# Attention on eight cores: query and key slots placed by one on-chip transfer each, and rows of maxima by small transfers

**Trace summary.** One profiled execution on the slowest core, in us unless ns is written; L12 is line 12 of the kernel. 1 busy time (PEld: TensorE's weight loads), 2 busy tenths in 40 slices (PEclk: granted clock), 3 DMA queues, 4 the chain that ended last, 5 costly groups with the idle time before them and its releaser, 6 DMA issues.

```text
span 112.7 us, 3982 instructions; the slowest of 8 cores (110.3 to 112.7 us)
## 1 busy us (share of the span) xinstructions
PE 94.2 (84%) x1646; PEld 55.9 (50%) x1646; DVE 70.3 (62%) x148; ACT 62.7 (56%) x132; POOL 29.7 (26%) x70
## 2 busy tenths in 40 slices
PE   5999689999999558998898876677869999999460
PEld 2346255586766336675453444343334474677340
DVE  0584959968639459378899889898792116013431
ACT  4208893375664345556986585977774446364000
POOL 7903964977020200014100200112000007400211
PEclk9999999999999975599999999975555899999985
DMA  2789997084323884300000000000000000100000
GB/s 64 168 179 215 178 253 216 31 196 141 84 100 112 239 195 125 145 28 3 6 0 6 0 6 0 0 6 0 0 0 6 0 9 0 45 7 6 0 23 23
DMA packets 9259, 7.93 MB, mean 70 GB/s; under 512 B 1998, under 2 KB 8110, under 8 KB 9242
## 3 DMA queue, kind: packets, MB, share of 16 engines
q1 hardware_dynamic: 8954, 7.62, 26.4%
q10 hardware_dynamic: 288, 0.07, 0.3%
HBM read 5.06 MB, written 2.62 MB: 68 GB/s over the span
## 4 chain that ended last, share of the span: by engine, by line
PE 56%; ACT 12%; issue 8%; DMA 6%; DVE 5%; POOL 5%; SPq 4%; POOLq 1%; ACTq 0%; DVEq 0%
PE ps L803 15%; PE ps L771 12%; ACT pr L960 9%; PE ps L596 7%; DMA qs<-q_scr 6%; PE ps L704 6%; POOL xn L504 3%; DVE hm L1065 2%; PE ps L784 2%; PE ps L812 2%; PE ps L649 2%; PE ps L818 2%; PE ps L624 2%; SPq L445 1%; SPq L458 1%
## 5 line engine op out<-in xcount | busy, mean ns | idle before, releaser
L960 ACT ACTIVATE pr<-ps 128x512 f32<-128x512 f32 (+3 forms) x80 | 40.1, 552 | 19.5 <-PE ps L784 12.2
L1065 DVE TENSOR_REDUCE hm<-ps 128x2 f32<-128x1024 f32 (+3 forms) x32 | 31.6, 1022 | 6.6 <-PE ps L704 5.0
L771 PE MATMUL ps<-qs,kb 51*64 51x128 bf16 (+3 forms) x432 | 18.6, 268 | 6.6 <-ACT pr L960 6.6
L803 PE MATMUL ps<-pr,v 128*9 128x128 f32 (+3 forms) x432 | 19.3, 318 | 0.3 <-ACT pr L960 0.3
L771 PEld LDWEIGHTS ps<-qs,kb 51*64 51x64 bf16 x432 | 10.2, 115 | 18.0 <-ACT pr L960 9.1
L1065 DVE TENSOR_REDUCE negm<-ps 128x2 f32<-128x1024 f32 (+3 forms) x16 | 12.5, 822 | 5.8 <-PE ps L711 5.7
L704 PE MATMUL ps<-kb,qs 51*64 51x512 bf16 (+3 forms) x128 | 12.9, 407 | 1.8 <-issue 1.1
L803 PEld LDWEIGHTS ps<-pr,v 128*9 128x9 f32 x432 | 10.1, 91 | 6.8 <-issue 1.3
L704 PE MATMUL ps<-kprod,qm 64*64 64x512 f32 (+3 forms) x128 | 11.1, 439 | 0.5 <-issue 0.5
L567 POOL CAST mcut<-negm 128x8 bf16<-128x8 f32 (+1 forms) x8 | 1.5, 188 | 31.3 <-DVE negm L1070 23.5
L596 PE MATMUL ps<-warm 128*128 128x512 bf16 x24 | 8.1, 511 | 1.2 <-DVE warm L1031 1.2
(11 more groups left out here) (123 smaller groups left out, 128.0 us busy)
## 6 DMA issues: line engine op xcount, KB each, us to landing
k_scr<-kparts SPq DMA_DIRECT2D x2, 384.0 KB, 3.8
kb<-k_scr SPq DMA_DIRECT2D x2, 288.0 KB
rope<-in_rope SPq DMA_DIRECT2D x2, 256.0 KB, 6.2
rope<-in_rope SPq DMA_DIRECT2D x1, 512.0 KB, 6.9
q_scr<-qparts SPq DMA_DIRECT2D x4, 128.0 KB, 3.6
k_scr<-kparts SPq DMA_DIRECT2D x2, 256.0 KB, 3.3
kb<-k_scr SPq DMA_DIRECT2D x2, 192.0 KB
late<-in_late SPq DMA_DIRECT2D x1, 320.0 KB, 4.0
```

The source lines that it names most:

```text
L771: last[c] = pe.matmul(ps[QB * kh:QB * (kh + 1), banks[c], col:col + w], keys, qs[R * c:R * c + ROWS, half, 2 * g + e, at:at + w], start=(c ...
L803: mm = pe.matmul(ps[VQ * i:VQ * i + VC, PV_BANK, at:at + w], v[:, kt, c * PAIRS + 2 * g + e, :], pr[:, n % PR, c, col:col + w], start=(kt ...
L960: act.activation(pr[:, u % PR, c, 0:w], ps[:, S_BANK[S_AT["s", u, c] % S_RING], 0:w], ACT.Exp, scale=SCALE).then_inc(exp_done, 1)
L1065: ins = dve.tensor_reduce(to[:, :, x - xs[0]], ps[:, bank:bank + 2, col:col + n], AX_X, ALU.max, negate=True)
```

**Starting point.**

| | before |
|---|---|
| time, median of 3 runs (lowest to highest) | 115.42 us (115.37 to 117.0) |
| the profiled execution: time / span of its slowest core | 114.6 us / 112.7 us |
| spans of the 8 cores | 110.3 to 112.7 us |
| busy: TensorE / VectorE / ScalarE / GpSimd | 94.2 / 70.3 / 62.7 / 29.7 us |
| DMA moved | 7.93 MB, 9259 packets |

**Computes.**

```python
n = layernorm(x)                                  # x: 4 x 1024 x 128, f32
q, k, v = heads(n @ qkv_w + qkv_b)                # 16 heads of 8 dimensions
q, k = rotary(q), rotary(k)
s = where(causal_mask, -inf, (q @ k.T) * 8**-0.5)
x = x + merge(softmax(s) @ v) @ out_w + out_b
x = x + real(ifft(fft(layernorm(x)) @ w)) + bias
```

**Patch.** The slots of a half are copied from `kparts`/`qparts` into `kb`/`qs` by one transfer on chip for each slot, for all heads (24 transfers); DRAM and the selection matmuls are gone. The stack has now 64 rows for a side, zeroed by GpSimd where nothing lies, with a head-major layout: row 8d holds ones (`kb`) or, for d = 0, 2, 4, 6, a cut of the maximum (`qs`; the fourth cut is zero), rows 8d+2 to 8d+7 the slots. Maxima's rows of batches 1 to 7 go from one copy out of PSUM (`stage`) by two small transfers into `qs`; those of batches 0 and 8 are copied into `mrow` and added by matmuls of ones. The order lists are new, `s` units can carry zero matmuls (`s7.2` has two), warm-ups are 14 + 3 + 10 and not 22 + 2, the early loads have another order, two of four late rows of the layer norm are on ScalarE, and one of two early copies out of PSUM and two pairs of `qm` heads are on VectorE.

```diff
-DIRECT = (0, 1, 2, 3, 4, 5, 6, 7, 8,)
+DIRECT = (0, 8,)
-WARM_UPS = (22, 2)
+WARM_UPS = (14, 3, 10)
...
+        def k_rows(half, n):
+            return kb[FIRST_SLOT + n:P:STEP, half].rearrange("r j t -> r (j t)"), kparts[:, half, K_PART[n]]
+        def q_rows(half, n):
+            return qs[FIRST_SLOT + n:P:STEP, half].rearrange("r j t -> r (j t)"), qparts[:, half, Q_PART[n]]
+        def stack_wait(engine, half):
+            engine.wait_ge(q_in[half], 16 * SLOTS)
+            for h in range(half + 1):
+                engine.wait_ge(k_in[h], 16 * SLOTS)
+            engine.wait_ge(rows_set, 16)
...
             def load_rows(sp, b):
                 sp.wait_ge(staged[b], 1)
-                stack_wait(sp, BATCHES[b][1], BATCHES[b][0])
-                for c in range(SIDES):
-                    for e in range(2):
-                        sp.dma_start(row_places(b, c)[:, e, :], stage[PARTS * n * c:PARTS * n * (c + 1), b, e * QB:(e + 1) * QB]).then_inc(rows_in[b], 16)
+                for e in range(2):
+                    sp.dma_start(qs[0:P:2 * STEP, half, 2 * g + e, at:at + len(xs) * QB],
+                                 stage[0:SIDES * CUTS * len(xs), b, e * QB:(e + 1) * QB]).then_inc(rows_in[b], 16)
...
             def send_q(half, a):
                 sp.wait_ge((q_part0, q_part1, q_part2)[a], half + 1)
-                for slots in Q_SLOTS[a]:
-                    sp.dma_start(*q_out_rows(half, a, slots)).then_inc(q_sent[half], 16)
+                for n in range(SLOTS):
+                    if Q_PART[n] == a:
+                        sp.dma_start(*q_rows(half, n)).then_inc(q_in[half], 16)
...
             send_q(0, 0)
+            load_tables()
+            send_k(0, 0)
             send_q(0, 1)
-            send_k(0, 0)
             send_q(0, 2)
             send_k(0, 1)
+            send_q(1, 0)
             send_k(0, 2)
             send_k(1, 0)
-            send_q(1, 0)
             send_k(1, 1)
+            send_k(1, 2)
             send_q(1, 1)
-            send_k(1, 2)
+            load_rows(sp, 1)
             send_q(1, 2)
-            fetch(0, 0)
-            fetch(1, 0)
-            load_tables()
-            fetch(1, 1)
+            load_rows(sp, 2)
...
+            pool.memset(qs[:].rearrange("r h j t -> r (h j t)").bitcast(F32), 0.0).then_inc(qs_zeroed, 1)
+            pool.memset(kb[:].rearrange("r h j t -> r (h j t)").bitcast(F32), 0.0).then_inc(kb_zeroed, 1)
...
-            def select(u):
...
-            def turned_scores(n):
+            def turned_scores(n, zeros):
...
-                banks = [s_wait(pe, S_AT["s", n, c]) for c in range(SIDES)]
+                banks = [s_wait(pe, S_AT["s", n, 0])]
+                keep_warm(zeros, banks[0])
+                banks.append(s_wait(pe, S_AT["s", n, 1]))
...
+                if b in DIRECT:
+                    for e, kt, x, w, col in pieces:
+                        at = (x - xs[0]) * QB
+                        for c in range(SIDES):
+                            for kh in range(2):
+                                last[c] = pe.matmul(ps[QB * kh:QB * (kh + 1), banks[c], col:col + w], ones[R * c:R * c + PARTS, :],
+                                                    mrow[R * c:R * c + PARTS, e, at:at + w], start=False, stop=True, skip_group_check=True)
```

More of the change, by code:

```diff
@@ L37 @@
 ROWS = PART0 + SLOTS * HD
[L38 to L41, removed]
 SEL_ROWS = ROWS
-assert ROWS <= R
+STEP = HD
+FIRST_SLOT = STEP - SLOTS
+CUTS = PARTS + 1
+assert FIRST_SLOT > 0 and 2 * CUTS == HD and HD * STEP == R
 VC = HD + 1
@@ L174, in build @@
         jm = sb("jm", [P, JM])
-        sel = sb("sel", [P, 2 * PARTS * SEL_COLS + SEL_PAD], BF16)
-        kones = sb("kones", [P, 1])
+        ones = sb("ones", [P, QB], BF16)
+        mrow = sb("mrow", [P, 2, HQ], BF16)
         rope = sb("rope", [P, 2, T])
@@ L214, in build @@
         mrest = sb("mrest", [P, NB, SIDES, HT])
-        mcut = sb("mcut", [P, NB, SIDES * PARTS * HT], BF16)
-        stage = sb("stage", [SIDES * PARTS * HT, NB, P], BF16)
+        mcut = sb("mcut", [P, NB, SIDES * CUTS * HT], BF16)
+        stage = sb("stage", [SIDES * CUTS * HT, NB, P], BF16)
         pr = sb("pr", [P, PR, SIDES, BANK])
@@ L254, in build @@
         q_rotated, k_rotated = sem("q_rotated"), sem("k_rotated")
-        qm_done = sem("qm_done")
+        qm_done = [sem(f"qm_done{g}") for g in range(F32_BATCHES)]
         q_part0, q_part1, q_part2, q_rested = sem("q_part0"), sem("q_part1"), sem("q_part2"), sem("q_rested")
         k_part0, k_part1, k_part2, k_rested = sem("k_part0"), sem("k_part1"), sem("k_part2"), sem("k_rested")
-        q_sent, k_sent = [sem("q_sent0"), sem("q_sent1")], [sem("k_sent0"), sem("k_sent1")]
-        stack_in = [[sem(f"stack_in{h}_{n}") for n in range(len(FETCHES[h]))] for h in range(2)]
-        selected = [sem(f"selected{g}") for g in range(SEL_QUADS)]
+        q_in, k_in = [sem("q_in0"), sem("q_in1")], [sem("k_in0"), sem("k_in1")]
         bvw_done, pre_read = sem("bvw_done"), sem("pre_read")
@@ L347, in cut_maxima @@
             n = len(BATCHES[b][2])
[L348 to L353, removed]
+            return mcut[:, b, 0:SIDES * CUTS * n].rearrange("p (c a x) -> p c a x", c=SIDES, a=CUTS)
         def copy_rows(copy, b, c):
@@ L358, in copy_rows @@
             if b not in DIRECT:
-                return copy(stage[0:SIDES * PARTS * n, b, :], turned[0:SIDES * PARTS * n, 0:P]).then_inc(staged[b], 1)
-            return copy(row_places(b, c).rearrange("a e (x q) -> a e x q", x=n),
+                return copy(stage[0:SIDES * CUTS * n, b, :], turned[0:SIDES * CUTS * n, 0:P]).then_inc(staged[b], 1)
+            return copy(mrow[R * c:R * c + PARTS, :, 0:n * QB].rearrange("a e (x q) -> a e x q", x=n),
                         turned[R * c:R * c + PARTS, 0:n * P].rearrange("a (x e q) -> a e x q", x=n, e=2)).then_inc(rows_in[b], 1)
[L363 to L371, removed]
         def oraw_columns(b):
@@ L399, in load_rows @@
             def load_rows(sp, b):
-                n = len(BATCHES[b][2])
+                g, half, xs = BATCHES[b]
+                at = queries(b, xs[0]).start
                 sp.wait_ge(staged[b], 1)
-                stack_wait(sp, BATCHES[b][1], BATCHES[b][0])
-                for c in range(SIDES):
-                    for e in range(2):
-                        sp.dma_start(row_places(b, c)[:, e, :], stage[PARTS * n * c:PARTS * n * (c + 1), b, e * QB:(e + 1) * QB]).then_inc(rows_in[b], 16)
+                for e in range(2):
+                    sp.dma_start(qs[0:P:2 * STEP, half, 2 * g + e, at:at + len(xs) * QB],
+                                 stage[0:SIDES * CUTS * len(xs), b, e * QB:(e + 1) * QB]).then_inc(rows_in[b], 16)
             def store(sp, n):
@@ L418, in _ @@
             sp.dma_start(xk[:, 2:4, :], x_v[:, 2:4]).then_inc(x_in[1], 16)
+            sp.dma_start(wqk[:, 0:2, :].rearrange("p j d -> p (j d)"), first_in[:, D:3 * D]).then_inc(wq_in, 16)
+            sp.dma_start(rope[:, 0, 0:HALF], rope_in[:, 0, 0:HALF]).then_inc(rope_early, 16)
+            sp.dma_start(wqk[:, 2:4, :].rearrange("p j d -> p (j d)"), first_in[:, 3 * D:5 * D]).then_inc(wk_in, 16)
+            sp.dma_start(rope[:, 1, 0:HALF], rope_in[:, 1, 0:HALF]).then_inc(rope_early, 16)
             sp.dma_start(xk[:, 4:8, :], x_v[:, 4:8]).then_inc(x_in[2], 16)
-            sp.dma_start(wqk[:, 0:2, :].rearrange("p j d -> p (j d)"), first_in[:, D:3 * D]).then_inc(wq_in, 16)
-            for j in range(2):
-                sp.dma_start(rope[:, j, 0:HALF], rope_in[:, j, 0:HALF]).then_inc(rope_early, 16)
-            sp.dma_start(wqk[:, 2:4, :].rearrange("p j d -> p (j d)"), first_in[:, 3 * D:5 * D]).then_inc(wk_in, 16)
             for c in range(SIDES):
@@ L427, in _ @@
             sp.dma_start(rope[:, :, HALF:], rope_in[:, :, HALF:]).then_inc(rope_late, 16)
-            for c in range(SIDES):
-                sp.dma_start(sel[R * c:R * (c + 1), 0:2 * PARTS * SEL_COLS].rearrange("p (w c) -> p w c", c=SEL_COLS),
-                             sel_in.rearrange("p (w c) -> p w c", w=2 * PARTS)[:, :, 0:SEL_COLS]).then_inc(sel_done, 16)
             sp.dma_start(identb[:], identb_in).then_inc(identb_done, 16)
             sp.dma_start(wv[:], first_in[:, 5 * D:6 * D]).then_inc(wv_done, 16)
-            n = (PAIRS - SEL_QUADS) * HALF
-            for c in range(SIDES):
-                sp.dma_start(kb[R * c:R * c + PARTS].rearrange("r h j t -> r (h j t)")[:, 2 * SEL_QUADS * HALF:],
-                             ones_in.rearrange("r (h t) -> r h t", h=1)[:, :, 0:n].to_broadcast([PARTS, 2, n])).then_inc(rows_set, 16)
+            sp.wait_ge(kb_zeroed, 1)
+            sp.dma_start(kb[0:P:2 * STEP].rearrange("r h j t -> r h (j t)"),
+                         ones_in[0:1].rearrange("r (h t) -> r h t", h=1).to_broadcast([SIDES * CUTS, 2, PAIRS * HALF])).then_inc(rows_set, 16)
+            sp.wait_ge(qs_zeroed, 1)
             def send_q(half, a):
                 sp.wait_ge((q_part0, q_part1, q_part2)[a], half + 1)
```

(134 more changed lines are left out.)

56 lines of the change are left out of this document (22 added, 34 removed), and 16 rows, old and new, of tables (ACT_TEXT, PE_TEXT).

**Forecast.** The prediction took the changed stage to be bound largely by TensorE's own work, with VectorE's reductions beside it. Gains of 4.8 + 1.5 + 1 less 2.5 us gave 4.8 us and a forecast of 110.6 us, range 107.0 to 114.3.

**Effect.** The kernel now needs 12.0% less time.

The kernel after the change takes 101.87 us (median of 4 runs, 101.51 to 102.08) against 115.86 us before: ratio 0.8802, 95% interval 0.8743 to 0.886, so 13.9 us or 12% less. The forecast was 110.6 us.

What follows compares the result with a forecast made beforehand.

Steps and rivals of the forecast that it cites:

- 4.8 us of select matmuls: First two quads' select matmuls on TensorE (3.1 + 1.7 us) are removed, counted as 4.8 us less.
- the stages from 70 to 90 us: Late stages, the second half of them at granted clock 0.58, probably keep their length; a lower clock could eat some gain.
- The whole sum of 4.8 us: Net gain forecast: 4.8 select matmuls + 1.5 gap + 1 copies - 2.5 added matmuls = 4.8 us.
- the stacks of slots: Last second-half part ready near 27 us; with issues and landing, the stacks stand at 31 to 33 us, not 40.
- the gap between 30 and 41 us: Wait before the second half's first matmuls: about 1.5 us gained, the rest being covered by other work.
- zero matmuls, warm-ups and matmuls of ones: Added TensorE work: 10 zero matmuls, 3 warm-ups, ones in first and last batch; about 2.5 us cost, partly in idle time.
- the 1 us that the forecast took off for copies on ScalarE and VectorE: About 1 us gained from ScalarE's and VectorE's copies where they gate TensorE.
- The way to the other side: Slot transfers and tables queue on SyncE, first scores 5 us later, clock falls: 116.5 us; slower by over 2% had 0.07.

**Why the prediction was wrong.**

The forecast was faster, 110.6 us in a range of 107.0 to 114.3; the kernel took 101.87 us against 115.86 us (ratio 0.8802, 0.8743 to 0.886). The direction held and the size did not.

The main cause of the measured outcome is the new orders of the engines' work, which empty the end of the kernel. On the slowest core, what stands behind the last of VectorE's maxima reductions of the second half took 30.6 us before and 21.6 us after: 9.0 of the 12.9 us by which the span fell. The second cause is that the second half's reductions start 4.1 us sooner (37.4 and not 41.5 us), largely because the selection's matmuls are gone: with dead ones of the same number and widths put back, they started at 41.6 us again. The reductions themselves take as long as before (40.6 and 40.8 us).

Neither change brings the gain alone. Orders of before on the new transfers took 119.47 us (ratio 1.0294), with 32.1 us behind the last reduction. New orders from the second half's first maxima on, with slots through DRAM, selection and row copies kept (the old path), took 110.81 us (0.9595): 20.5 us behind the last reduction, but the reductions stretched to 46.1 us, in part at half of TensorE's clock. Both together take 101.87 us (0.8802). The clock goes with this: a mean granted clock of 0.99 to 1.00 on all cores of the profiled execution, and 0.89 to 0.91 before.

A ladder from before to after, in parts that runs separate:

| step | ratio reached | us |
|---|---|---|
| new orders from the second half on, old path | 0.9595 | 4.7 |
| the gap at 37 to 41 us filled with zero matmuls | 0.9258 | 3.9 |
| selection's matmuls gone (dead ones put back in the kernel after: 0.9113) | | 3.6 |
| the rest: earlier slots and tables, fewer copies, the first stage's order | 0.8802 | 1.7 |

The last line is a remainder (115.9 x (0.9258 - 0.8802) = 5.3 us, less 3.6), not a measurement. By the intervals the first and third steps are sure to about 1.3 us and the second to 1.7 us, so the remainder may be nothing. The ladder holds in this order of steps alone: the 3.9 us were gained where, without the zeros, the clock stayed low for some 16 us, and in the kernel before it stayed low for some 6 us behind the same gap.

Point by point:

- That 4.8 us of select matmuls would be gained was right in mechanism and near in size. Dead matmuls of the same number and widths, put back into the kernel after, cost 3.6 us. They had 4.4 us of busy time.
- That the stages from 70 to 90 us, in part at a low clock, would keep their length is the step that failed most. It put at nothing what the new orders do, although they were in the diff. The whole sum of 4.8 us was about the way to the second half, and that part came near: its reductions started 4.1 us sooner. The 9.0 us more came behind the last reduction, in 21.6 us and not 30.6. One part of it is the place of the work: with the value matmuls of two batches put late again, the kernel lost 3.2 us (0.9076), as 72 more of them stood behind the last reduction. Another is the clock. Before, TensorE was busy for 2.45 of the 4 us from 68 us and then ran at 1.2 GHz (granted clock 0.50) from about 75 to 88 us; after, it was busy for 3.64 and then 3.93 of 4 us and stayed at 2.4 GHz. On the chain of the kernel before, 16 value matmuls took 1.83 us in the slow stretch and 0.98 us behind it, and 8 score matmuls 0.69 us in it and 0.46 us ahead of it; TensorE has some 5 us on the chain between the last reduction and 88 us, so the low clock cost about 2 us there, which is an estimate from these rows. Adding zero matmuls to the kernel before, nothing else, gained 3.4 us (0.9703) and raised the clock to 0.95. How the rest of the 9.0 us divides is open.
- That the stacks of slots would be whole at 31 to 33 us rather than 40 missed: the last part was ready at 28.7 us, but the last slot was issued at 33.6 us and landed at 36.9 us. In front of it stood the other slots, at 0.6 us of SyncE each, and two transfers of maxima's rows (1.3 us).
- Taking about 1.5 us from the gap between 30 and 41 us, with the rest of the wait covered by other work, left out what follows the gap: the clock fell behind it. On the old path with new orders, cores with a clock of 0.92 had spans of 108.2 us and a core with 0.989 had 102.4 us, in one run; filling the gap with idle matmuls there gained 3.9 us. What the fall behind this gap cost the kernel before, where it was shorter, was not measured alone.
- That zero matmuls, warm-ups and matmuls of ones would cost 2.5 us was partly tested: without the 10 zeros between scores the kernel took 102.61 us (0.8837), the same within the intervals. No cost of theirs is seen; the warm-ups and the ones were not tried alone, and neither was the 1 us that the forecast took off for copies on ScalarE and VectorE.
- Missing from the sum was the latency of the rows' transfers. In the new orders no such transfer is on the chain; in the old ones, run on the new transfers, they stood four times on the chain, 9.5 us together, and that kernel was slower than the one before. Turning the maxima's rows earlier is thus a part of the orders that the transfers need; it was not tried alone.
- The way to the other side, first scores 5 us later behind SyncE's queue and a time of 116.5 us, came true in small part: their first matmuls start at 28.6 us and not 26.8, TensorE was busy for 9.06 of the 10 us from 20 us with other work, and the clock did not fall. The queue is real all the same: the chain of the kernel after runs through SyncE's issues for 16 us.

TensorE's granted clock has two levels here, 0.50 and 1.00 in whole stretches. The Trainium skill ("TensorE: Matmul & The Clock Gate", "What's actually happening") says the same: an engine that idled gets only half of the pulses of its clock, 1.2 and not 2.4 GHz. The Trainium skill says in the same page, section "HAM oscillation — how this bites in real kernels", that waits for DMAs bring the clock down again and again until the work is laid out so that the engine stays busy. The traces agree: behind the wait from 37 to 41 us the granted clock fell to 0.50, and where zero matmuls filled this wait it was 1.00 from 40 to 48 us.

The rows' transfers on the chain, with the old orders on the new transfers, landed 1.75 to 1.81 us after their issue, at 4 KB each. The Trainium skill ("DMA: Bandwidth & Descriptors", "Anatomy of one DMA") puts the part of a transfer that does not depend on its size at about 2 us, for transfers issued by GpSimd; those here were issued by SyncE and come near it.

Open: how the 9.0 us behind the last reduction divide between the places of the values, the earlier turning of rows, the other work moved ahead of it and the clock. A hand-made order with values early on the old path took 121.57 us (1.0473) through new waits of its own, so it does not answer this.

**What to carry to other kernels.**

When a change comes with new orders of work, cut the kernel at the last instruction of the stage that one engine sets (here VectorE's reductions), and ask how much of the other engines' work is left behind it: work moved in front of the cut is gained, and here it was more than what the transfers saved. Where the profile shows stretches at half of TensorE's clock, look for what the engine did in the stretch before, and count the work done later at half speed, not just the wait. A small transfer in place of a copy put about 2.4 us on the chain at each place where its result was used at once, and none where the order asked for it earlier, so judge the transfer and the order together. A single move out of a tuned order says little on what that order is worth.

**What the runs showed of the hardware.**

- The clock fell behind thin stretches, not only behind long idle ones. Before the fall at 75 us TensorE was busy for 2.45 of 4 us, in pieces, with waits of up to 0.6 us that ScalarE's exp ended. In the kernel after, 2.79 busy of the 4 us from 36 us did not bring it down on the slowest core.
- One program, eight cores, different falls: in one run of the new orders on the old path spans of 102.4 to 108.2 us with clocks of 0.989 to 0.921.
- Adding matmuls of zeros shortened a kernel twice, by 3.4 us (kernel before) and 3.9 us (new orders on the old path).
- In the kernel after, the 12 slot transfers of 128 KB from on-chip memory to on-chip memory took 3.1 us each to land at the median, 12 of 64 KB took 2.2 us, and each cost SyncE 0.6 us to issue.
